# Another order of the same items on every engine of a four-layer attention kernel, with other counts of unread matmuls

### What does this kernel compute?

```python
x = x + _L0_conv_ref(_gn(x), ...)   # 8 heads, 256 x 256 scores, a bias by relative position
x = x + _L1_conv_ref(_gn(x), ...)   # 16 heads, rotary embedding, 256 x 256 scores
x = x + _L2_conv_ref(_gn(x), ...)   # 16 heads, chunks of 64 queries see 128 keys
x = x + _L3_conv_ref(_gn(x), ...)   # axial: attention along rows plus attention along columns

# the core of layers 0 to 2
scores = jnp.einsum('bhqd,bhkd->bhqk', q, k) * SCALE
attn = jax.nn.softmax(scores, axis=-1)
o = jnp.einsum('bhqk,bhkd->bhqd', attn, v)
# the core of layer 3
r_attn = jax.nn.softmax(r_qk, axis=-1); r_out = jnp.einsum('bhwk,bhkd->bhwd', r_attn, v)
c_attn = jax.nn.softmax(c_qk, axis=-1); c_out = jnp.einsum('bwhg,bgwd->bhwd', c_attn, v)
out = jnp.einsum('bhwd,ed->bhwe', r_out + c_out, Wo) + bo
```

### Which lines change?

Every number of `TIMES`, `BIAS_ROWS`, `LAGS` and `FILLS` is another; no other line of the kernel is touched. The places run to 20652 in place of 12973, which means nothing by itself, as only their order counts. The counts of unread matmuls add up to 701 in place of 734, ahead of 121 items in place of 128; by unit 0 to 15 they were 153, 61, 88, 71, 130, 51, 83, 15, 6, 0, 28, 4, 4, 12, 1, 27 and are 108, 133, 72, 84, 91, 62, 62, 32, 2, 0, 35, 0, 1, 0, 2, 17.

```diff
 TIMES = {
...
-    "v_columns": {12: [11681.96], 13: [12251.16], 14: [12563.16], 15: [12842.97]},
-    "axial_scores": {12: [11517.8], 13: [11666.84], 14: [12068.38], 15: [12383.83]},
-    "axial_turn": {12: [11675.95], 13: [12082.15], 14: [12454.69], 15: [12624.49]},
-    "axial_rows": {12: [11853.8], 13: [12142.6], 14: [12698.99], 15: [12727.63]},
-    "axial_cols": {12: [11859.79], 13: [12296.57], 14: [12702.37], 15: [12942.65]},
-    "axial_out": {12: [12441.16], 13: [12607.89], 14: [12898.01], 15: [12972.91]},
+    "v_columns": {12: [18226.31], 13: [19467.96], 14: [19952.79], 15: [20120.33]},
+    "axial_scores": {12: [17902.14], 13: [18471.03], 14: [19176.71], 15: [19766.84]},
+    "axial_turn": {12: [18526.59], 13: [19198.14], 14: [19786.54], 15: [20105.14]},
+    "axial_rows": {12: [18826.64], 13: [19341.86], 14: [20383.22], 15: [20465.34]},
+    "axial_cols": {12: [19004.2], 13: [19521.37], 14: [20568.01], 15: [20570.61]},
+    "axial_out": {12: [19923.97], 13: [20035.07], 14: [20635.2], 15: [20652.22]},
 }
 
-BIAS_ROWS = (-144.36, -86.49)
+BIAS_ROWS = (-302.05, -218.84)
...
 LAGS = {
-    "tensor": {"values": 1.453},
...
+    "tensor": {"values": 75.11},
...
 FILLS = {
-    ("gn_mean", 2): 3, ("proj", 1, "xr"): 6, ("proj", 1, "qk"): 20, ("proj", 1, "v"): 7, ("scores", 0, 0): 18,
-    ("scores", 0, 1): 15, ("scores", 0, 2): 5, ("scores", 0, 3): 8, ("gn_mean", 3): 8, ("maxrows", 0, 0): 2,
...
-    ("axial_out", 14): 1, ("axial_out", 15): 23,
+    ("proj", 1, "xr"): 6, ("gn_mean", 2): 3, ("proj", 1, "qk"): 20, ("proj", 1, "v"): 22, ("scores", 0, 0): 2,
+    ("scores", 0, 1): 22, ("scores", 0, 2): 10, ("scores", 0, 3): 8, ("gn_mean", 3): 6, ("maxrows", 0, 0): 2,
...
+    ("proj", 14, "k"): 2, ("gn_mean", 15): 14, ("proj", 15, "v"): 2, ("axial_cols", 15): 1,
 }
```

More of the change, by code:

```diff
@@ L219 @@
 TIMES = {
[L220 to L231, removed]
@@ L232 @@
-    "proj": {0: [79.49, 144.89, 226.03], 1: [284.1, 287.93, 322.29], 2: [644.14, 861.51, 950.64],
[11 rows of a table removed]
-    "scores": {0: [360.65, 383.26, 393.55, 411.46, 592.57, 606.75, 629.07, 629.08],
[15 rows of a table removed]
-    "max_parts": {0: [483.11, 704.31], 1: [952.04, 1378.94], 2: [1795.06, 2090.65], 3: [2661.08, 2878.41],
-        4: [3022.97, 4065.56], 5: [4438.75, 4945.76], 6: [5645.26, 6397.01], 7: [6789.69, 7697.06],
-        8: [8060.82, 8288.08], 9: [8791.84, 8986.76], 10: [9826.57, 10225.94], 11: [10483.14, 11249.67]},
@@ L263 @@
[L263 to L266, removed]
[15 rows of a table removed]
-    "values": {0: [1065.16, 1287.31], 1: [2279.51, 2301.62], 2: [2738.78, 2889.46], 3: [3460.42, 3647.98],
[4 rows of a table removed]
@@ L287 @@
-    "normalise": {0: [1121.77, 1319.1], 1: [2288.97, 2305.68], 2: [2738.83, 3059.97], 3: [3520.26, 3770],
[4 rows of a table removed]
-    "turn_back": {0: [1304.91, 1342.3], 1: [2451.54, 2522.08], 2: [2895.6, 3106.72], 3: [3576.37, 3776.61],
[4 rows of a table removed]
-    "out": {0: [1507.05], 1: [2582.1], 2: [3198.07], 3: [4227.04], 4: [5110.14], 5: [6341.75], 6: [7561.32],
-        7: [8676.18], 8: [9461.77], 9: [10094.09], 10: [11207.73], 11: [12045.91]},
-    "v_middle": {8: [7284.99], 9: [8383.86], 10: [10335.56], 11: [10349.5]},
-    "v_store": {12: [11472.39], 13: [11650.33], 14: [12312.95], 15: [12666.15]},
@@ L301 @@
-    "v_columns": {12: [11681.96], 13: [12251.16], 14: [12563.16], 15: [12842.97]},
-    "axial_scores": {12: [11517.8], 13: [11666.84], 14: [12068.38], 15: [12383.83]},
-    "axial_turn": {12: [11675.95], 13: [12082.15], 14: [12454.69], 15: [12624.49]},
-    "axial_rows": {12: [11853.8], 13: [12142.6], 14: [12698.99], 15: [12727.63]},
-    "axial_cols": {12: [11859.79], 13: [12296.57], 14: [12702.37], 15: [12942.65]},
-    "axial_out": {12: [12441.16], 13: [12607.89], 14: [12898.01], 15: [12972.91]},
+    "gn_stats": {0: [111.77], 1: [157.84], 2: [307.3], 3: [435.2], 4: [2464.67], 5: [4172.93], 6: [5547.41],
+        7: [7729.84], 8: [9511.04], 9: [10761.4], 10: [12608.79], 11: [14445.46], 12: [15725.62], 13: [16836.59],
+        14: [18400.09], 15: [19150.32]},
@@ new lines @@
+    "gn_mean": {0: [257.46], 1: [298.77], 2: [586.29], 3: [1092.08], 4: [2711.29], 5: [4400.99], 6: [5828.74],
+        7: [8084.3], 8: [10000.92], 9: [11951.12], 10: [13485.26], 11: [14625.35], 12: [16498.52], 13: [17065.79],
+        14: [18564.51], 15: [19251.8]},
+    "gn_rstd": {0: [284.13], 1: [377.8], 2: [1017.12], 3: [1195.56], 4: [2814.19], 5: [4421.85], 6: [6255.58],
+        7: [8284.48], 8: [10099.41], 9: [12271.42], 10: [13985.28], 11: [14806.55], 12: [16555.45], 13: [17408.51],
+        14: [18611.28], 15: [19355.95]},
@@ new lines @@
+    "gn_apply": {0: [314.67], 1: [441.95], 2: [1127.51], 3: [1513.64], 4: [2857.55], 5: [4520.22], 6: [6495.63],
+        7: [8645.62], 8: [10296.07], 9: [12272.47], 10: [14142.33], 11: [15243.85], 12: [16835], 13: [17827.55],
+        14: [18850.99], 15: [19418.63]},
+    "proj": {0: [339.37, 441.68, 518.96], 1: [562.61, 595.87, 766.82], 2: [1288.08, 1511.06, 1722.33],
[11 rows of a table added]
+    "scores": {0: [820.95, 858.42, 871.53, 884.39, 1279.58, 1279.59, 1279.6, 1280.13],
[15 rows of a table added]
+    "max_parts": {0: [1236.27, 1428.91], 1: [1765.55, 1972.26], 2: [2638.66, 3273.24], 3: [4180.61, 4442.11],
+        4: [4731.63, 5822.64], 5: [7095.27, 8119.51], 6: [9308.86, 10368.27], 7: [11030.87, 12404.97],
+        8: [13083.62, 13764.71], 9: [14318.25, 14738.63], 10: [16299.74, 16592.9], 11: [17007.43, 17549.33]},
@@ new lines @@
+    "maxrows": {0: [1279.54, 1463.15], 1: [1777.65, 2487.41], 2: [2954.84, 3341.7], 3: [4186.58, 4540.35],
+        4: [4913.1, 6317.8], 5: [7414.76, 8179.36], 6: [9311.45, 10454.72], 7: [11223.7, 12554.75],
+        8: [13209.73, 13895.32], 9: [14499.22, 15015.68], 10: [16330.66, 16679.82], 11: [17212.14, 18131.95]},
+    "exp": {0: [1422.3, 1430.22, 1565.07, 1656.22, 1725.54, 1736.14, 1787.63, 1834.92],
[15 rows of a table added]
+    "values": {0: [1678.76, 1844.5], 1: [3125.24, 3126.23], 2: [4012.79, 4433.46], 3: [5205.11, 5535.5],
[4 rows of a table added]
@@ new lines @@
+    "normalise": {0: [1771.22, 1926.78], 1: [3289.39, 3314.44], 2: [4224.09, 4751.84], 3: [5311.9, 5708.45],
[4 rows of a table added]
+    "turn_back": {0: [1793.87, 1992.89], 1: [3596.79, 3743.87], 2: [4338.31, 4811.2], 3: [5428.41, 5861.64],
[4 rows of a table added]
+    "out": {0: [2303.07], 1: [4019.03], 2: [5045.33], 3: [6684.9], 4: [8266.36], 5: [10449.26], 6: [12235.05],
+        7: [14115.85], 8: [15421.18], 9: [16636.85], 10: [17621.02], 11: [19089.38]},
+    "v_middle": {8: [11970.11], 9: [13677.02], 10: [16190.45], 11: [16294.35]},
@@ new lines @@
+    "v_store": {12: [18047.18], 13: [18521.39], 14: [19660.05], 15: [19719.74]},
+    "v_columns": {12: [18226.31], 13: [19467.96], 14: [19952.79], 15: [20120.33]},
[3 more added lines that the diff above has]
+    "axial_cols": {12: [19004.2], 13: [19521.37], 14: [20568.01], 15: [20570.61]},
@@ L307 @@
+    "axial_out": {12: [19923.97], 13: [20035.07], 14: [20635.2], 15: [20652.22]},
 }
-BIAS_ROWS = (-144.36, -86.49)
+BIAS_ROWS = (-302.05, -218.84)
 LAGS = {
-    "tensor": {"values": 1.453},
-    "vector": {"axial_cols": -7.141, "axial_out": -2.613, "axial_scores": 23.968, "axial_turn": -95.042,
-        "bias_rows": 23.968, "exp": -7.297, "gn_apply": -53.272, "gn_mean": 23.968, "gn_stats": 21.026,
-        "normalise": -34.223, "out": 25.419, "proj": 8.052, "scores": -8.586, "split1": -54.048, "turn_back": -24.725},
-    "scalar": {"axial_rows": -11.52, "axial_scores": 61.511, "axial_turn": 10.242, "exp": 18.334, "gn_apply": 27.851,
-        "gn_stats": 42.868, "maxrows": 28.66, "out": -9.234, "proj": 26.198, "split1": -61.03, "split2": -32.639},
-    "gpsimd": {"gn_rstd": -28.636, "gn_stats": 42.597, "max_parts": -67.713, "normalise": 26.483, "proj": 79.972,
-        "split1": 3.142, "split2": 0.631},
-    "sync": {"axial_out": 265.033, "maxrows": -108.631, "split1": 143.785, "split2": 143.785, "v_columns": -54.679,
-        "v_middle": 76.488, "v_store": -16.382},
+    "tensor": {"values": 75.11},
+    "vector": {"axial_cols": -11.153, "axial_out": 15.282, "axial_scores": -28.297, "axial_turn": -177.592,
+        "bias_rows": -28.297, "exp": -35.612, "gn_apply": -77.162, "gn_mean": -28.297, "gn_stats": -55.906,
+        "normalise": -28.982, "out": -11.18, "proj": -12.282, "scores": -37.53, "split1": -69.252,
+        "turn_back": -19.842},
+    "scalar": {"axial_rows": -7.456, "axial_scores": 182.481, "axial_turn": -75.466, "exp": 20.388,
+        "gn_apply": 10.968, "gn_stats": -258.124, "maxrows": 11.072, "out": 35.406, "proj": 37.57, "split1": -94.692,
+        "split2": -0.313},
+    "gpsimd": {"gn_rstd": -22.386, "gn_stats": 39.834, "max_parts": -85.506, "normalise": 1.815, "proj": 118.866,
+        "split1": -2.338, "split2": 2.924},
+    "sync": {"axial_out": 95.477, "maxrows": -189.046, "split1": 303.517, "split2": 303.517, "v_columns": -150.643,
```

(51 more changed lines are left out.)

### What did one profiled run look like?

The page is one execution under the profiler, slowest core; times in us unless marked ns, Lnnn a source line. Parts: engine busy times, 40 slices in busy tenths (PEclk is TensorE's granted clock), DMA queues, the critical chain, the costliest instruction groups (busy, mean ns, idle before and its releaser), DMA issues.

```text
span 335.1 us, 8355 instructions
## 1 busy us (share of the span) xinstructions
PE 307.1 (92%) x3219; PEld 245.8 (73%) x3228; DVE 217.5 (65%) x492; ACT 153.5 (46%) x277; POOL 112.4 (34%) x214
## 2 busy tenths in 40 slices
PE   5794988998999989999989999999999999999995
PEld 1573776775878757777776776778877889888885
DVE  1541757878798956956878865767486645845522
ACT  2131134353643476477284568647535653525120
POOL 5493111126730680591591332415232300201000
PEclk9997899999999999999999999999999999999999
DMA  4523977413420150042051372504462001101221
GB/s 145 152 64 102 323 123 176 112 38 79 125 65 4 28 162 3 3 127 65 4 147 43 82 223 79 159 4 114 111 177 48 4 32 53 46 0 33 83 75 63
DMA packets 34751, 29.14 MB, mean 87 GB/s; under 512 B 4680, under 2 KB 33264, under 8 KB 34712
## 3 DMA queue, kind: packets, MB, share of 16 engines
q1 hardware_dynamic: 34344, 28.44, 31.1%
q10 hardware_dynamic: 368, 0.16, 0.2%
HBM read 9.48 MB, written 2.12 MB: 35 GB/s over the span
## 4 chain that ended last, share of the span: by engine, by line
PE 67%; POOL 11%; DVE 6%; DMA 6%; issue 5%; SPq 2%; ACT 1%; ACTq 0%; POOLq 0%; DVEq 0%
PE m_ps L1261 11%; PE m_ps L1381 7%; PE o_ps L1360 6%; PE o_ps L1207 6%; PE t_ps L1327 5%; PE m_ps L1268 5%; PE s_ps L1289 5%; DMA q_st<-max_t 4%; PE m_ps L1394 3%; PE s_ps L1298 2%; PE m_ps L1420 2%; POOL swapped L822 2%; POOL k_st L749 2%; PE m_ps L1373 2%; PE m_ps L1411 2%
## 5 line engine op out<-in xcount | busy, mean ns | idle before, releaser
L925 ACT ACTIVATE prob<-t_ps,lift 128x512 f32<-128x512 f32 x128 | 83.3, 684 | 50.8 <-DVE t_ps L1090 20.4
L1082 DVE TENSOR_REDUCE neg_max<-s_ps 128x2 f32<-128x512 f32 x96 | 62.3, 680 | 19.7 <-PE s_ps L1289 19.4
L1207 PE MATMUL o_ps<-idle_bf 128*128 128x104 bf16 x734 | 55.7, 211 | 0.0
L1207 PEld LDWEIGHTS o_ps<-idle_bf 128*128 128x128 bf16 x734 | 45.4, 99 | 7.4 <-issue 2.1
L1261 PE MATMUL m_ps<-xn,w_sb 128*128 128x256 f32 x192 | 45.9, 383 | 0.8 <-issue 0.8
L1289 PE MATMUL s_ps<-k_st,q_st 96*128 96x256 bf16 x192 | 35.6, 277 | 7.2 <-issue 7.0
L1261 PEld LDWEIGHTS m_ps<-xn,w_sb 128*128 128x128 f32 x192 | 34.8, 190 | 5.3 <-issue 0.9
L1327 PE MATMUL t_ps<-q_st,k_st 98*128 98x256 bf16 x192 | 34.3, 273 | 1.9 <-DMA q_st<-max_t 1.8
L1360 PE MATMUL o_ps<-prob,v_sb 128*32 128x256 f32 (+2 forms) x768 | 35.6, 312 | 0.2
L1381 PE MATMUL m_ps<-o_ch,w_out_sb 128*128 128x256 f32 x128 | 29.4, 383 | 0.0
L816 POOL TENSOR_TENSOR o_turned<-o_turned,inv_sum 128x128 f32<-128x128 f32 x40 | 16.0, 402 | 35.4 <-DVE inv_sum L1099 34.7
(11 more groups left out here) (114 smaller groups left out, 475.7 us busy)
## 6 DMA issues: line engine op xcount, KB each, us to landing
q_st<-high SPq DMA_DIRECT2D x24, 128.0 KB, 2.4
k_st<-high SPq DMA_DIRECT2D x24, 128.0 KB, 2.4
w_sb<-in_w SPq DMA_DIRECT2D x3, 768.0 KB, 5.3
bias_kq<-bias_dram SPq DMA_DIRECT2D x2, 1024.0 KB, 7.7
q_st<-mid SPq DMA_DIRECT2D x16, 128.0 KB, 2.4
k_st<-mid SPq DMA_DIRECT2D x16, 128.0 KB, 2.4
x_in<-in_x SPq DMA_DIRECT2D x4, 256.0 KB, 3.1
bias_qk<-bias_bf_dram SPq DMA_DIRECT2D x2, 512.0 KB, 4.6
```

The lines of the kernel that those rows point to most:

```text
L925: nc.scalar.activation(prob[(n - 1) % NPROB][:], t_ps[(n - 1) % 2][:, :], ACT.Exp, scale=SCALE, bias=lift[:]).then_inc(exp_done, 1)
L1082: v.tensor_reduce(out=neg_max[turn_of(u) % 2][:, :, j], in_=s_ps[(n - 1) % 2][:, :].rearrange("p (q k) -> p q k", q=2), axis=AX.X, op=ALU. ...
L1207: mm(o_ps[(quad - 1) % 2][:, 512 - FILL_COLS:512], idle_bf[:], idle_bf[:, 0:FILL_COLS], start=False, stop=True, skip_group_check=True)
```

### How long did it take before?

| | before |
|---|---|
| median of 3 runs | 336.05 us (335.15 to 336.15) |
| profiled execution: time, span | 336.85 us, 335.1 us |
| PE busy | 307.1 us (92%) |
| DVE busy | 217.5 us (65%) |
| ACT busy | 153.5 us (46%) |
| POOL busy | 112.4 us (34%) |
| mean granted TensorE clock | 0.99 |
| unread matmuls (L1207) | 734, 55.7 us busy |

### What was expected?

The prediction took TensorE to bound the kernel. Unread matmuls 0.8 us, the end 1.2 us and the middle 1 us sum to 3 us: 336.05 - 3.0 = 333.0 us, with a range of 328.0 to 338.0 us.

### Did it help?

Faster: a run takes 1.5% less time than it did.

The new kernel takes 330.53 us (median of 4 runs, 329.44 to 331.54) beside 335.69 us before: the ratio is 0.9846 with a 95% interval of 0.9807 to 0.9885. That is 5.2 us less, with an interval of 3.9 to 6.5 us.

The account below looks back on a forecast made before the run.

Parts of the forecast that it names:

- TensorE bounds the kernel, and an order can gain only by its short waits, by the unread matmuls or at the end: Whole kernel: TensorE is busy 28.00 to 29.33 of 30 us; computing instructions and their time stay the same.
- 33 unread matmuls fewer, half of them counted, are worth 0.8 us: TensorE's unread matmuls: 33 fewer at 46 ns each are worth 1.5 us where they delayed work; half counted, 0.8 us.
- the end is worth 1.2 us, as the output of image 14 covers VectorE's addition for image 15: Images 14 and 15: rows and columns precede both outputs, filling the last output's wait, 1.2 us if stored values return.
- the middle is worth 1 us, with the least confidence: First two thirds: another order closes some waits for stacks, maxima and VectorE; room 2 us per 30 us stretch, estimate 1 us.
- the strongest way to the other side: new waits of 1 us appear ahead of six units, 339 us: Crowded first 210 us: scores move closer to their DMAs and reductions, adding 6 us; chance of slower by over 0.3%: 0.25.

### Why was the prediction right in its direction and its range, and off in its terms?

It forecast 333.0 us with a range of 328.0 to 338.0; 330.53 us was measured. The gain forecast was 3 us (from the 336.05 us measured until then), the measured one 5.2 us. The range reached from 8 us below the kernel before to 2 us above it, so that it holds says little of the terms. That the sum came so near is in part luck: the 0.8 us counted for the unread matmuls is not a term of its own, and the first 68 us, which no term had, gave about as much.

**The main cause.** Between about 68 and 304 us of the span the new order puts more ready work between the small results of VectorE and GpSimd (row maxima, group moments) and the TensorE instructions that need them: with this stretch alone in the new form, items 79 to 603 of 622, the kernel took 330.45 us beside 335.24 us. Over the 20 turns of row maxima there, computing matmuls fill 71.1 us in place of 60.1 us between the scores and the turn. TensorE's waits for those two results fell from 5.1 us to 1.8 us in this kernel, and to 1.1 us in the new one. The gain comes only with counts of unread matmuls that fit the order, or with none.

**That the order carries the gain, and that the counts can take it away.** With no unread matmul in this stretch the old order took 337.94 us and the new one 331.32 us, 6.6 us apart, while TensorE's waits there were 18.4 and 13.2 us. The counts are a condition: the new order with the old counts took 336.04 us, the old order with the new counts 337.13 us, and both are no better than the 335.3 to 335.7 us of the kernel before. With the new order and the old counts TensorE's waits for the two results of GpSimd were only 1.3 us, so these waits alone do not set the time: TensorE was idle or at unread matmuls alone for 18.7 us of the stretch, beside 14.7 us with the new counts and 17.7 to 19.8 us in four traces with the old order and counts. The reading is that a count is fitted to the wait at its item in its own order, and elsewhere stands ahead of work that is ready and makes the other engines wait in turn; no run isolates this.

**Step "TensorE bounds the kernel, and an order can gain only by its short waits, by the unread matmuls or at the end": held.** PE is 92% busy before and 93% after, and in the middle the waits fell from 7.9 to 4.8 us. With 23 unread matmuls fewer there, 46 ns each, that is 3.1 + 1.1 = 4.2 us, beside the 4.0 us by which the two traces differ in this stretch. The account closes for this pair; for the new order with the old counts it would not have foretold the time, as said above.

**Step "33 unread matmuls fewer, half of them counted, are worth 0.8 us": not borne out as a term of its own.** With 36 fewer in one place near 47 us, and nothing else changed, the kernel took 336.06 us beside 335.24 us. A wait of 1.11 us for ScalarE took their place (in the profiled execution TensorE also ran 18 others at 1.2 GHz, 1.77 us in place of 0.99 us), and the next scores that wait for a DMA started at 56.03 us in both kernels. That unread matmuls lie on the chain of waits does not say that the time without them is shorter: their share of the chain rose from 6.0 to 7.5% in the faster kernel. In the middle 445 of them, 20.5 us by 46 ns, could all be left out at a cost of 2.2 us in the old order (337.94 beside 335.74 us). In the new order the kernel was 4.4 us faster than before without them and 4.8 us faster with them, with intervals of 1.8 to 6.3 us and 3.8 to 6.0 us, so no cost is shown there. They stood in time that TensorE would not have used otherwise: in the old order idle time grew from 8.4 to 19.6 us as 11.5 us of unread matmuls went, and the stretch got longer because the computing matmuls took 218.9 us in place of 215.8 us, at a lower mean clock (0.975 beside 0.99). The 1.1 us above is an account of one pair of traces, valid with the order that came with it.

**Step "the end is worth 1.2 us, as the output of image 14 covers VectorE's addition for image 15": held in its mechanism, its size not settled.** In both traces with the new tail the last output comes 1.43 us earlier, counted from the end of the middle (24.19 us in place of 25.62). With the new tail alone the kernel took 334.58 us beside 335.24 us, 0.7 us faster with an interval of 0.1 to 1.4, which holds the 1.2 us and much less.

**Step "the middle is worth 1 us, with the least confidence": mis-sized; this is the term that was wrong.** It measured 4.8 us alone (3.8 to 6.0), and 4.0 us between the traces. The room was read from a window of 30 us with 2 us of idle time, and not from TensorE's waits over the whole middle by who released them: 5.1 of 7.9 us were for two results of GpSimd, which an order can move. It also left out that unread matmuls hide waits: with them gone, the same stretch of the old order shows 11.1 us of waits for these two results and not 5.1 us.

**Step "the strongest way to the other side: new waits of 1 us appear ahead of six units, 339 us": did not come, but the danger was real.** The new kernel has one wait of 1.0 us in the middle, at issue, and 1.6 us in three shorter ones for a stack's DMA, where the kernel before had 0.3 us. With TensorE's order alone taken over, in two parts between 68 and 221 us, and the other engines left as they were, the kernel took 347.70 us beside 335.32 us, 12.4 us slower, with TensorE waiting for VectorE, ScalarE and GpSimd.

**The head was in no term.** Between the two traces the first 68 us seem to give 1.7 us. The head alone in its new form took 334.48 us beside 335.24 us, 0.8 us faster (0.2 to 1.4). The old head takes 66.29 to 68.64 us in eight traces, the new one 66.98 and 67.41 us in two, so the first pair of traces says little of it. The three parts alone give 0.8 + 4.8 + 0.7 = 6.3 us, beside 5.2 us for all together with its interval up to 6.5 us.

**What stays open.** Which of the many moves in the middle count most was not tried. The account by waits points at those that lead to the turns of the maxima and to the group means, but no run moved these alone. Why the old counts take the gain from the new order is argued and not shown.

### What carries over to other kernels?

Where TensorE is over 90% busy, list its waits by releaser over the whole stage, add the time of unread matmuls to them, and look for small results that pass two other engines: give them more ready work between source and use, on all engines together, as one engine's order alone can cost more than the whole gain. Unread matmuls hide waits: judge two orders without them, and then fit the counts anew to the order chosen. Splice two schedules at points where every engine has done the same set of items; the parts then tell where a gain sits, while two single traces gave 1.7 us for the head and the runs 0.8 us (0.2 to 1.4).

### What did the runs show of the hardware that was not expected?

Without unread matmuls in the middle, the clock fell to its lower level of 1.2 GHz in parts of it, though no wait there was longer than 1.9 us: its mean over the execution was 0.975 in the old order and 0.968 in the new, beside 0.99 and 0.995 with them. The computing matmuls of the stretch then took 218.9 and 218.6 us in place of 215.8 and 215.9 us. In the new order the window from 90 to 115 us had 0.73, and the kernel was still 4.4 us faster than before. The Trainium skill, "TensorE: Matmul & The Clock Gate", section "What's actually happening", says that the throttled state is the default and that activity releases it; the traces agree, as the clock is lower where unread matmuls were taken out.

The kernel with three smaller counts had the same span as before, 333.45 beside 333.3 us by medians, but was 0.8 us slower: the rest of its time, outside the span, was 2.6 us in the median beside 1.8 us, with 2.5 us or more in seven of ten executions. No run tells why.
